# Later prologue projections, one key copy on ScalarE's queue, and the values' bias folded into the output row

### What is the reference?

```python
# x: 8 x 1024 x 256, 16 heads of 16, 8 experts
x = x + 0.5 * ffn(layernorm(x))     # top-2 experts; an expert over capacity (1280) keeps nothing
x = x + attention(layernorm(x))
x = x + 0.5 * ffn(layernorm(x))

def attention(x):
    q = x @ Wq.T + bq
    k, v = split(x @ Wkv.T + bkv)
    dots = (q * hd ** -0.5) @ k.T                  # per head
    attn = softmax(where(causal, -1e9, dots))
    return (attn @ v) @ Wo.T + bo
```

### Which lines change?

Four of the five prologue projections are placed six units later. Of the six key copies of each half of stack 0, five are still issued by SyncE, and the last (third part) by ScalarE after its query loads. The values' bias is not added in each eviction of `ont`: since every softmax row sums to one, the bias times the output weights is computed once in the prologue (two matmuls, an eviction, and an addition on GpSimd) and added to the output bias row. Each `ont` eviction is then one copy of 512 columns instead of two of 256 with a bias.

```diff
-    "pro_qk": (10, 20, 29, 38, 47),
+    "pro_qk": (10, 26, 35, 44, 53),
...
-    plan += [(3, "use", "v", j) for j in range(2, 4)] + [(3, "use", "qk", 1, 0), (3, "qload", 1), (3, "warm", WARM[1])]
+    plan += [(3, "use", "v", j) for j in range(2, 4)]
+    if spec:
+        plan += [(3, "use", "bias")]
+    plan += [(3, "use", "qk", 1, 0), (3, "qload", 1), (3, "warm", WARM[1])]
...
-                        for r, times, part in RUNS:
+                        for r, times, part in RUNS[:2]:
                             for copy in range(times):
                                 rows = slice((r + copy) * HD, (r + copy + 1) * HD)
                                 eng.dma_start(k_stack[rows, hq, :, cols],
...
+                elif kind == "use" and a[0] == "bias":
+                    eng.wait_ge(sig.misc_free, n("use", 2))
+                    nc.gpsimd.tensor_tensor(bo_row[:, 0, :], bo_row[:, 0, :], xg_t[:, 0, 0:D], ALU.add)
...
+                elif what == "bias":
+                    nc.scalar.activation(xg_t[:, 0, 0:D], bank[:, 0:D], ACT.Copy).then_inc(sig.misc_free, 1)
...
                 elif what == "ont":
-                    for dc in range(DC):
-                        last = nc.scalar.activation(o_t[:, dc, :], bank[:, dc * 2 * P:(dc + 1) * 2 * P],
-                                                    ACT.Identity, bias=v_bias[:, dc:dc + 1])
-                    last.then_inc(sig.misc_free, 1)
+                    nc.scalar.activation(o_t[:, :, :], pair_view(bank), ACT.Copy).then_inc(sig.misc_free, 1)
...
-                    for dc in range(DC):
-                        last = nc.scalar.activation(o_t_late[:, dc, :], late_bank[0][:, dc * 2 * P:(dc + 1) * 2 * P],
-                                                    ACT.Identity, bias=v_bias[:, dc:dc + 1])
-                    last.then_inc(sig.late_free, 1)
+                    nc.scalar.activation(o_t_late, pair_view(late_bank[0]), ACT.Copy).then_inc(sig.late_free, 1)
...
+                    eng.dma_start(k_stack[rows, 0, :, cols],
+                                  part_dram[0, 1, part, :, cols].rearrange("(d h) c -> d h c", h=HG))\
+                       .then_inc(landed, 16)
...
+                elif what == "bias":
+                    for dc in range(DC):
+                        last = nc.tensor.matmul(bank[:, 0:D], v_bias[:, dc:dc + 1].to_broadcast([P, P]), w_o[:, dc, :],
+                                                start=dc == 0, stop=dc == DC - 1)
```

### What did one profiled run look like?

How to read it: one execution, slowest core, us unless ns; L and a number is a source line. 1 busy time by engine, 2 the same in 40 slices (tenths; PEclk the granted TensorE clock), 3 DMA queues, 4 the chain that set the end, 5 groups by cost and what they waited for, 6 DMA issues and landing times.

```text
span 1364.3 us, 25092 instructions
## 1 busy us (share of the span) xinstructions
PE 1257.0 (92%) x8697; PEld 600.3 (44%) x8697; DVE 1092.6 (80%) x3521; ACT 940.5 (69%) x1697; POOL 397.8 (29%) x508
## 2 busy tenths in 40 slices
PE   7789999999999999999999999999999999999874
PEld 5333344444454444454444444544445544444332
DVE  5798888778887888878887788878888788789744
ACT  2257776777767777767777777677777677776752
POOL 4323332322232322332323333323222323222111
PEclk9989999999999999999999999999999999999887
DMA  5770333542325444334435433254342143330001
GB/s 143 137 126 13 71 70 59 101 91 57 69 39 101 90 70 71 60 65 89 70 59 101 71 75 69 40 101 90 70 71 55 33 96 71 59 71 31 1 1 34
DMA packets 57832, 95.18 MB, mean 70 GB/s; under 512 B 8352, under 2 KB 51488, under 8 KB 51744
## 3 DMA queue, kind: packets, MB, share of 16 engines
q1 hardware_dynamic: 54800, 91.52, 35.8%
q10 hardware_dynamic: 2896, 1.98, 0.6%
HBM read 59.91 MB, written 33.55 MB: 69 GB/s over the span
## 4 chain that ended last, share of the span: by engine, by line
PE 60%; DVE 23%; ACT 7%; issue 4%; DVEq 3%; POOL 2%; DMA 1%; SPq 1%; ACTq 0%; POOLq 0%
PE o_bank L1340 15%; PE s L1321 13%; PE st L1306 12%; DVE s L1027 10%; PE misc L1222 6%; PE misc L1206 4%; PE misc L1214 4%; DVE max_full L1031 3%; ACT probs L867 3%; PE misc L547 3%; DVEq L1040 2%; ACT q_stack L854 2%; DVE xn L523 1%; DMA part_dram<-parts 1%; DVE stats L514 1%
## 5 line engine op out<-in xcount | busy, mean ns | idle before, releaser
L867 ACT ACTIVATE probs<-st 128x512 f32<-128x512 f32 (+1 forms) x1216 | 632.8, 582 | 191.0 <-PE st L1306 120.9
L1027 DVE CUSTOM_DVE_ANT_0 s<-s,causal 128x128 f32<-128x128 f32 (+3 forms) x1024 | 496.4, 506 | 118.2 <-PE s L1321 113.3
L1321 PE MATMUL s<-k_stack,q_stack 96*128 96x512 bf16 (+3 forms) x1536 | 494.9, 332 | 36.3 <-DVE max_diag L1027 17.9
L1306 PE MATMUL st<-q_stack,k_stack 108*128 108x512 bf16 (+3 forms) x1536 | 484.9, 328 | 12.8 <-ACT probs L867 12.2
L1031 DVE TENSOR_REDUCE max_full<-s 128x1 f32<-128x512 f32 x512 | 349.8, 683 | 44.0 <-PE s L1321 44.0
L1340 PE MATMUL o_bank<-probs,v_aug 128*17 128x512 f32 (+3 forms) x3072 | 324.9, 495 | 5.5 <-POOL probs L739 5.3
L1321 PEld LDWEIGHTS s<-k_stack,q_stack 96*128 96x128 bf16 x1536 | 149.5, 98 | 369.5 <-DVE max_diag L1027 161.2
L739 POOL TENSOR_SCALAR_AFFINE_SELECT probs<-probs 128x512 f32<-128x512 f32 x256 | 162.8, 636 | 468.3 <-ACT probs L867 467.9
L1306 PEld LDWEIGHTS st<-q_stack,k_stack 108*128 108x128 bf16 x1536 | 150.5, 98 | 98.3 <-ACT probs L867 37.4
L751 POOL TENSOR_TENSOR qk<-qk,parts 128x512 f32<-128x512 f32 x64 | 74.5, 1164 | 280.5 <-ACT parts L827 280.5
L1027 DVE DVE_READ_ACCUMULATOR2_ANT max_diag<- 128x1 f32 x1024 | 144.0, 141 | 0.1
(11 more groups left out here) (113 smaller groups left out, 886.0 us busy)
## 6 DMA issues: line engine op xcount, KB each, us to landing
part_dram<-parts SPq DMA_DIRECT2D x128, 192.0 KB, 2.8
k_stack<-part_dram SPq DMA_DIRECT2D x186, 128.0 KB, 7.3
q_stack<-part_dram SPq DMA_DIRECT2D x31, 384.0 KB, 4.9
x_all<-x SPq DMA_DIRECT2D x16, 512.0 KB, 11.5
q_stack<-part_dram SPq DMA_DIRECT2D x31, 256.0 KB, 7.4
out<-x_all SPq DMA_DIRECT2D x7, 1024.0 KB, 11.2
q_stack<-part_dram SPq DMA_DIRECT2D x31, 128.0 KB, 8.9
k_stack<-part_dram SPq DMA_DIRECT2D x12, 64.0 KB, 4.2
```

The source lines that it names most:

```text
L867: nc.scalar.activation(probs[:, g % 2, h - part:h + 1, 0:width], st_bank[i % 3][:, 0:share * width] .rearrange("p (h c) -> p h c", c=width ...
L1027: nc.vector.tensor_tensor_reduce(out=bank, in0=bank, in1=causal[:, CW - width:CW], scale=1.0, scalar=-BIG, op0=ALU.add, op1=ALU.max, accum ...
L1306: score = nc.tensor.matmul(st_bank[i % 3][:, part * width:(part + 1) * width], k_stack[0:KROWS + MROWS, hg, h, jb * P:(jb + 1) * P], q_sta ...
L1321: nc.tensor.matmul(s_bank[u % 3][:, 0:width], q_stack[0:KROWS, hm, h, ib * P:(ib + 1) * P], k_stack[0:KROWS, hm, h, j0:j0 + width], start= ...
```

### How long did it take before?

| | before |
|---|---|
| time, median of 3 | 1365.62 us |
| the profiled execution, its own time | 1366.13 us |
| its span | 1364.3 us |
| TensorE matmul busy | 1257.0 us (92%) |
| VectorE busy | 1092.6 us (80%) |
| ScalarE busy | 940.5 us (69%) |
| GpSimd busy | 397.8 us (29%) |
| mean granted TensorE clock | 0.983 |

### What was predicted before the run?

The prediction took VectorE, standing still for 6.75 us, to set the prologue's pace. It summed 4.9 + 0.3 + 1.3 + 0.5 - 0.7 = 6.3 us less, 1359.3 us, 8 in 10 between 1356.4 and 1362.6.

### Faster or slower?

Run time stayed within half a per cent, down by 0.40%.

| | before | after |
|---|---|---|
| time, median | 1365.41 us (6 runs, 1364.72 to 1366.5) | 1359.73 us (6 runs, 1359.31 to 1362.69) |
| ratio | | 0.9960, 95% interval 0.9948 to 0.9971 |
| profiled execution, its own time | 1366.13 us | 1362.69 us |
| its span | 1364.3 us | 1361.0 us |
| TensorE / VectorE busy | 1257.0 / 1092.6 us | 1259.4 / 1090.7 us |

The kernel is 5.5 us faster by the ratio (interval 4.0 to 7.1 us). The profiled execution after is the slowest of its six, so its span shows less: 3.3 us.

A forecast was written before the change was run, and what follows sets the result against it.

The forecast's parts named there:

- The store behind the loads: Prologue: the change does not move the store, issued after the 1.5 MB of loads for stack 1 either way.
- 4.9 us in the prologue: Prologue: units and five small operations fill VectorE's 6.75 us gap, up to 4.9 us off ahead of the first score.
- No new wait should take its room: Prologue: the last projection is still cut by about 69.5, ahead of its new place, so no new wait.
- my case of a slower kernel: Prologue: late stack 1 loads stop unit 48 at the old place, additions paid in full; 1367.3 us, chance 0.03 slower.
- 0.3 us for a kept clock: Prologue: a shorter pause of TensorE may keep its clock up, 0.3 us less.
- 0.7 us for the additions: Prologue: two added matmuls, their eviction and key copies on ScalarE's queue, less SyncE's earlier store, cost net 0.7 us.
- 1.3 us in the batches: Batches: two evictions of 0.47 us become one of about 0.60, shortening TensorE's waits, 1.3 us less.
- 0.5 us in the epilogue: Epilogue: the same merging of two evictions into one gives 0.5 us less.

The follow-up runs named there:

- the fold alone: Only the values' bias folded into the output row, placement and key copies as before, against the kernel before: 1364.16 us against 1367.07, ratio 0.9983.

### Why was the prediction right, and where it missed?

**The cause.** The main cause is the place of the last stack's two projections. Moved alone, six units later, they took the kernel from 1365.71 to 1361.06 us, which is all of the change's gain within the intervals (5.1 us, 3.1 to 7.0, against 5.5 us, 4.0 to 7.1). The eviction of the first of them waits for a store, and VectorE's part of the projection (the cast for the second bf16 part, called the job here) stood in its queue ahead of units that it could have reduced. The placement moves the projections' work on every engine, so no run singles out that job; the traces do. VectorE's pause ahead of it fell from 6.75 us to 2.12 us with the whole change, 2.46 us with the placement alone and 1.85 us with the last two projections alone.

**The store behind the loads: right.** I said that this store would still be issued behind the loads of stack 1. It was: issued at 52.84 before and 54.84 after, it took 8.72 and 8.44 us to land, against 3.00 us for the store at 45.67, which had no loads just ahead of it. The chain of waits shows both, before:

```profile
45.67 3.00 DMA part_dram<-parts
...
53.47 8.72 DMA part_dram<-parts
62.26 0.78 ACT qk L827
```

The Trainium skill, "DMA: Bandwidth & Descriptors", section "Queues, rings and completion order", says that each DMA engine consumes the descriptors of a ring in order; by that rule a store behind 1.5 MB waits for them, and the trace agrees with its 8.72 against 3.00 us.

**4.9 us in the prologue: right.** I took it as the time between the end of the job and the end of unit 50, as the units up to there would go ahead of the job. They did. The first attention score started 4.5 us sooner with the whole change (71.98 for 76.48), 4.8 us with the placement alone, 5.0 us with the last two projections alone. These differences hold a shift that is not the placement's: the first unit started at 32.73 before and at 33.85, 33.63 and 33.46 in those three. Counted from the first unit, the score came 43.75 us later before, and 38.13, 38.01 and 38.00 us later after. That is 5.6 to 5.8 us less: the 4.9, and up to 1.4 us of the clock (below), less 0.5 to 0.6 us by which the job came later, counted in the same way (32.30 us behind the first unit before, 32.92, 32.79 and 32.79 us in those three).

With three units instead of six it was 42.12 us, 1.6 us less, but the kernel's time did not change (1365.65 for 1365.71 us, at most 1.1 us less by the interval). So the times do not show a gain in proportion to the units moved, and why stays open. One difference between the two places is that the six-unit place also carries the five operations that finish the maxima into the pause. In the kernel before, the last of them ran beside a GpSimd operation and took 1.13 us; after, with GpSimd idle, it took 0.23. Before:

```profile
68.39 1.15 POOL L751 TENSOR_TENSOR qk<-qk,parts 128x512 f32<-128x512 f32 x1 [1.70 <-ACT parts L827]
68.50 1.13 DVE L1050 TENSOR_TENSOR max_parts<-max_rest,max_parts 128x16 bf16<-128x16 f32 x1
```

The Trainium skill, "SBUF — State Buffer", section "Who interferes with whom", says that a VectorE instruction with two SBUF inputs contends with a GpSimd one that reads SBUF, and that the one issued second blocks until the other ends; the trace agrees, as this operation ended at 69.63, 0.09 us behind GpSimd's 69.54.

**"No new wait should take its room": missed.** In the sum I looked only at the last projection; a stop of TensorE at unit 48, for the loads of stack 1, stood only in my case of a slower kernel. It came: TensorE stood there for 2.03 us with the whole change and 2.78 us with the placement alone. It cost little, because VectorE did the five small operations meanwhile. With TensorE brought there sooner, by matmuls that filled an earlier hole, the wait grew to 4.63 us and the score started at 71.96, which was 71.98. The new bound is another: the store's landing, and behind it the two projections, cut one after the other by ScalarE, GpSimd and VectorE. From the first one's eviction to the first score it is 7.99 us in all four traces with the last projections six units later (63.99 to 71.98 with the whole change), and was 14.22 us before (62.26 to 76.48).

**0.3 us for a kept clock: too small.** Before, TensorE stood for 6.90 us until 66.27. Its granted clock was 0.50 (1.2 GHz) from 62 to 74, and it then paced the stretch ahead of the first score: it was busy for all of 70 to 76, and VectorE's operations on 384 columns followed it every 0.64 us.

```profile
66.27 0.27 PE L1321 MATMUL s<-k_stack,q_stack 96*128 96x128 bf16 x1 [6.90 <-DVE max_diag L1027]
...
72.00:74.00 2.00, 2.00 (x9) 1.05 (x7) 1.62 (x7) 1.87 (x1) 1.15 (x1) 0.50 1.03 127
...
73.46 0.57 DVE L1027 CUSTOM_DVE_ANT_0 s<-s,causal 128x384 f32<-128x384 f32 x1
...
74.10 0.57 DVE L1027 CUSTOM_DVE_ANT_0 s<-s,causal 128x384 f32<-128x384 f32 x1
```

After, with the clock at 1.00, the same operations are 0.52 us apart:

```profile
68.00:70.00 2.00, 1.99 (x10) 0.46 (x9) 2.00 (x11) 1.45 (x2) 0.42 (x1) 1.00 1.04 131
...
69.36 0.60 DVE L1032 CUSTOM_DVE_ANT_0 s<-s,causal 128x384 f32<-128x384 f32 x1
...
69.88 0.60 DVE L1032 CUSTOM_DVE_ANT_0 s<-s,causal 128x384 f32<-128x384 f32 x1
```

From the place behind unit 50 in VectorE's queue to the first score it is 6.16 us before (70.32 to 76.48) and 6.06 us with three units instead of six, where the clock was 0.50 there too; it is 4.78 us after (67.20 to 71.98) and 4.78 or 4.79 us in the three other traces with six units, where the clock was 1.00 from 68 on. So the clock gave up to 1.4 us in place of 0.3 (an estimate from these traces; no run changed the clock there and nothing else). A clock fall does not cost time everywhere. In the changed kernel it was 0.50 at 46 to 48, where TensorE had been busy for only 0.66 of the 2 us from 42 to 44. Filling that hole brought 1.00 in 44 to 50 and changed the first score's start by 0.02 us, as TensorE is not the bound there.

**0.7 us for the additions: not settled.** The key copy alone made no difference in the trace: the first unit started at 32.73 as before, behind the warming matmuls. The kernel took 1367.14 for 1367.07 us. With the fold alone, which has the two added matmuls (0.86 us in the trace after, I had said 0.95), the first unit started 0.6 us later (33.32); with both additions beside the placement it was 0.2 us later than with the placement alone (33.85 for 33.63). Both are less than the 0.9 us by which the first unit moved between two kernels with the same code up to there (32.73 before and 33.63 with the placement alone).

**1.3 us in the batches: right in direction, somewhat low.** The fold alone gave 2.3 us in all (1.1 to 3.6). Each batch became 0.24 us shorter, one eviction's saving for four evictions; over seven batches that is about 1.7 us (an estimate, 7 x 0.24). A second effect is larger and was not foreseen. From the first batch to the second it took 160.5 to 160.6 us in the five traces without the fold. It took 159.3 us in two traces with the fold (the fold alone, and the whole change with warming matmuls added) and 161.8 us in that of the whole change. The difference lies at 328 to 334. There two of VectorE's small operations ran beside a GpSimd one in those five and in the whole change's (0.57 and 0.65 us before), and did not in the two others with the fold (0.21 and 0.23 us); in the whole change's trace the clock also fell to 0.50 for about 2 us. Whether the fold moves them apart, or the single execution does, isn't shown.

This is where the profiled execution after (1362.69 us, the slowest of six) lost its time. Against the trace with the warming matmuls added (1358.51 us), whose first batch ended its evictions at the same time (284.61 and 284.55), it is 2.5 us longer from the first batch to the second and 1.7 us longer between the last evictions of the seventh and the eighth batch, 4.2 us of the 4.3 by which the spans differ.

**0.5 us in the epilogue: not shown.** From the start of the last heads' eviction to the end of the span it was 25.5 us before, 25.6 us after and 25.1 us with the fold alone.

The predicted 1359.3 us against 1359.73 is thus nearer than its terms, and in part by luck: the clock gave up to 1.1 us more and the batches about 0.4 us more than I counted, the epilogue's 0.5 us cannot be seen, and the parts do not add up in the times. The placement alone timed at 5.6 us and the fold alone at 2.3 us, together they timed at 5.5 us, with intervals of 1.5 us to either side. Whether the fold's share comes fully on top stays open.

### What carries over to other kernels?

When an engine that sets the pace stands still in the middle of ready work, look for one job in its in-order queue that depends on a transfer, and move that job behind the ready work rather than speed up the transfer. Here six units were far enough, and three gave nothing that could be timed. Then look for what the same stretch waits for next: here the store's landing and the two projections cut behind it, 7.99 us in every such trace. Whether a further shift would bring more was not run. Ask too what the pause did to TensorE's clock, and who sets the pace while it is low: at 0.50 it cost up to 1.4 us where TensorE set the pace, and 0.02 us where it did not. A saving on an engine off the critical path counts once for each place where another engine really waits, here one in four.

### What did the runs show of the hardware that was not expected?

- In the changed kernel TensorE's granted clock fell to 0.50 at 46 to 48 although no single pause ahead of it in that stretch was longer than 1.15 us; it had been busy 0.66 us of 42 to 44 and 1.74 us of 44 to 46.
- A VectorE operation on 128x16 elements took 1.13 and 1.17 us in place of 0.23 and 0.17 when a GpSimd operation of 1.15 us had just begun, and 0.65 us beside a GpSimd select of 0.63 us.
- Executions of one and the same kernel spread by 3.4 us (before, 1364.79 to 1368.21 in 21 runs). One trace of each kernel was kept; between them, differences that no edit accounts for sit in three places: ahead of the first unit (32.73 or 33.63 with the same code up to there), the stretch at 328 to 334, and the stretch from the seventh batch's last heads' eviction to the last one of all (95.2 to 96.9 us).
- Distances within a trace repeat far better than times: from one batch to the next 159.43 to 159.46 us from the second batch to the fifth in the traces without the fold, and from the eviction behind the store to the first score 7.99 us in four traces.
